# Two fused hops of a graph network: first product a step later, banks of the turns and of the second product exchanged

### What does this kernel compute?

```
h = relu(layernorm(x))
h = proj(expmap0(h))
for W, b in ((W1, b1), (W2, b2)):            # hops 1 and 2, hyperbolic
    mv  = proj(mobius_matvec(W, h))          # h @ W.T, rescaled by tanh / arctanh of row norms
    h   = proj(mobius_add(mv, bias))
    xt  = logmap0(h)
    agg = segment_sum(edge_weight * xt[src], dst)
    h   = hyp_act(proj(expmap0(agg)))        # relu between log and exp maps
x = x + h
h = relu(layernorm(x))                       # hop 3
m = concat(edge_attr_0 * h[src], edge_attr_1 * h[src]) @ W.T + b
x = x + segment_sum(m, dst)
```

### What does the change do?

`Plan` is made with `after=2`, so that a group's chain starts two steps after its last turn instead of one, and everything behind it (second product, sums, end of the plan) moves a step. `multiply` and `take_product` of a quad move a step as well. The turns get two PSUM banks and the second product keeps one; the waits that guard the banks follow. There is one more buffer for turned quads.

```diff
--- before.py
+++ after.py
@@ -1313,9 +1313,9 @@
     def ps(n, shape):
         return ctx.enter_context(nc.psum_tensor(f"{name}_{n}", shape, F32))
 
-    plan = Plan([3, 4] + [7] * 13)
+    plan = Plan([3, 4] + [7] * 13, after=2)
     PARTS = 3
-    RAWS, TURNS, STAGES, XS = 8, 17, 4, 4
+    RAWS, TURNS, STAGES, XS = 8, 18, 4, 4
     nroots = 3 if normed else 2
     LATE = plan.begin[-PARTS]
     BY_DVE = 0 if normed else 2
@@ -1358,9 +1358,9 @@
      z, poly, small, log, f) = (sb(n, [P, GT]) for n in (
          "gap", "var", "clip", "arg", "th", "mag", "dirn", "xy2", "mag2", "pn", "den", "num", "al", "be", "n2", "t1",
          "inv_n", "nn", "inv_den", "z", "poly", "small", "log", "f"))
-    turn_ps = ps("turn_ps", [P, 4 * P])
+    turn_ps = [ps(f"turn_ps{i}", [P, 4 * P]) for i in range(2)]
     prod_ps = ps("prod_ps", [P, 2, 512])
-    again_ps = [ps(f"again_ps{i}", [P, 4 * D]) for i in range(2)]
+    again_ps = ps("again_ps", [P, 4 * D])
     held_ps = ps("held_ps", [P, P + D])
     lane_ps, bias_ps = held_ps[:, 0:P], held_ps[:, P:P + D]
 
@@ -1444,9 +1444,9 @@
             else:
                 wait_landed(pe, q)
 
-            at_least(pe, taken, q)
+            at_least(pe, taken, q - 1)
             for r in range(4):
-                last = pe.transpose(turn_ps[:, r * P:(r + 1) * P], raw_quad(q)[:, r * D:(r + 1) * D], c.ident[:, :])
+                last = pe.transpose(turn_ps[q % 2][:, r * P:(r + 1) * P], raw_quad(q)[:, r * D:(r + 1) * D], c.ident[:, :])
             last.then_inc(turned_ps, 1)
 
         def multiply(q):
@@ -1461,10 +1461,10 @@
         def multiply_again(p):
             pe.wait_ge(taken, p + 1)
 
-            at_least(pe, scaled, min(p - 1, LATE))
-            at_least(pe, late_scaled, p - 1 - LATE)
+            at_least(pe, scaled, min(p, LATE))
+            at_least(pe, late_scaled, p - LATE)
             for r in range(4):
-                last = pe.matmul(again_ps[p % 2][:, r * D:(r + 1) * D], turned[p % TURNS][:, r * P:(r + 1) * P],
+                last = pe.matmul(again_ps[:, r * D:(r + 1) * D], turned[p % TURNS][:, r * P:(r + 1) * P],
                                  c.w_t[layer][:, 0:D], start=True, stop=True)
             last.then_inc(multiplied_again, 1)
 
@@ -1501,7 +1501,7 @@
         for step in range(plan.steps):
             if early is not None and step == 2:
 
-                banks = (sum_ps[0], sum_ps[1], again_ps[0])
+                banks = (sum_ps[0], sum_ps[1], again_ps)
                 pe.wait_ge(rel_ready, 1)
                 for j in range(PAIRS):
                     for b in range(BLK):
@@ -1509,8 +1509,8 @@
                 last.then_inc(rel_ps, 1)
             if early is not None and step == plan.back[0]:
                 pe.wait_ge(listed, 1)
-            if 1 <= step <= NQ:
-                multiply(step - 1)
+            if 2 <= step <= NQ + 1:
+                multiply(step - 2)
             for n in plan.at(plan.seg, step):
                 sum_up(n, numbers.pop(n))
             if step < NQ:
@@ -1525,7 +1525,7 @@
             act.wait_ge(turned_ps, q + 1)
 
             at_least(act, multiplied_again, q - TURNS + 1)
-            act.activation(turned[q % TURNS][:, :], turn_ps[:, :], ACT.Copy if normed else ACT.Relu).then_inc(taken, 1)
+            act.activation(turned[q % TURNS][:, :], turn_ps[q % 2][:, :], ACT.Copy if normed else ACT.Relu).then_inc(taken, 1)
 
         def lift(q):
             par, k = place(q)
@@ -1566,7 +1566,7 @@
             act.wait_ge(late_factors, plan.group[p] - plan.group[LATE] + 1)
             at_least(act, added, p - RING + AHEAD + 1)
             for r in range(4):
-                last = act.activation(ring_quad(p)[:, r * D:(r + 1) * D], again_ps[p % 2][:, r * D:(r + 1) * D], ACT.Copy,
+                last = act.activation(ring_quad(p)[:, r * D:(r + 1) * D], again_ps[:, r * D:(r + 1) * D], ACT.Copy,
                                       scale=facs[par][:, k + r:k + r + 1])
             last.then_inc(late_scaled, 1)
 
@@ -1634,8 +1634,8 @@
                     evict(n)
             if not normed and step < NQ:
                 square(step)
-            if 1 <= step <= NQ:
-                take_product(step - 1)
+            if 2 <= step <= NQ + 1:
+                take_product(step - 2)
             if normed and step < NQ:
                 square(step)
 
@@ -1776,7 +1776,7 @@
                               bank[:, :].rearrange("p (q r) -> p q r", r=4))
             yield
             for w in range(WILD):
-                last = v.tensor_tensor(third[:, w], again_ps[0][:, :].rearrange("p (q r) -> p q r", r=4), early.pick[:, w], ALU.mult)
+                last = v.tensor_tensor(third[:, w], again_ps[:, :].rearrange("p (q r) -> p q r", r=4), early.pick[:, w], ALU.mult)
             yield from link(last)
             yield from link(v.tensor_reduce(third_rel[:, :, :], third[:, :, :, :], X, ALU.add))
             yield from link(v.tensor_scalar(c.rel[:, :, 8:8 + WILD].rearrange("p q w -> p w q"), third_rel[:, :, :], -1.0, None, ALU.add))
@@ -1836,7 +1836,7 @@
             par, k = place(p)
             dve.wait_ge(multiplied_again, p + 1)
             at_least(dve, added, p - RING + AHEAD + 1)
-            v.tensor_tensor(tiles(ring_quad(p)), tiles(again_ps[p % 2][:, :]), over(facs[par][:, k:k + 4], D),
+            v.tensor_tensor(tiles(ring_quad(p)), tiles(again_ps[:, :]), over(facs[par][:, k:k + 4], D),
                             ALU.mult).then_inc(scaled, 1)
 
         def add_bias(p, r):
```

### What does the profiler show before the change?

The page is one execution under the profiler, slowest core; times in us unless marked ns, Lnnn a source line. Parts: engine busy times, 40 slices in busy tenths (PEclk is TensorE's granted clock), DMA queues, the critical chain, the costliest instruction groups (busy, mean ns, idle before and its releaser), DMA issues. The chain is left out here.

```text
span 1885.8 us, 40567 instructions
## 1 busy us (share of the span) xinstructions
PE 1408.1 (75%) x10014; PEld 1282.0 (68%) x10014; DVE 1581.5 (84%) x6059; ACT 1343.1 (71%) x6481; POOL 1134.1 (60%) x1204
## 2 busy tenths in 40 slices
PE   1366888888887737688788878774158898888887
PEld 1256788888887637587777777764146787777776
DVE  5665999999996526589999999898259999999998
ACT  0489899999995336699999989986245565555551
POOL 3577777777740067777777766000477777777750
PEclk8578999999998957799999999998579999999999
DMA  2122333333331221134555545336324556655654
GB/s 57 41 60 75 90 105 107 105 107 107 104 87 51 73 66 54 53 95 113 145 150 143 141 135 146 91 105 181 94 75 131 155 158 161 162 157 154 164 145 130
DMA packets 302424, 211.00 MB, mean 112 GB/s; under 512 B 29448, under 2 KB 283207, under 8 KB 302167
## 3 DMA queue, kind: packets, MB, share of 16 engines
q1 hardware_dynamic: 264248, 130.25, 24.8%
q0 software_dynamic: 37920, 77.74, 15.3%
HBM read 130.62 MB, written 77.25 MB: 110 GB/s over the span
## 5 line engine op out<-in xcount | busy, mean ns | idle before, releaser
L2026 POOL DMA_INDIRECT ec_raw<-x,src_col x391 | 369.9, 946 | 280.9 <-issue 278.8
L1430 POOL DMA_INDIRECT eb_raw<-sums,src_col x391 | 376.5, 963 | 250.4 <-issue 233.7
L1430 POOL DMA_INDIRECT early_raw<-in_x,src_col x383 | 363.7, 950 | 127.3 <-issue 120.3
L2065 PE MATMUL ec_sum_ps<-ec_ring,ec_select 128*128 x1568 | 219.9, 290 | 47.1 <-DVE ec_stage L2215 37.1
L2065 PEld LDWEIGHTS ec_sum_ps<-ec_ring,ec_select 128*128 128x128 f32 x1568 | 196.7, 196 | 83.8 <-issue 77.2
L1482 PE MATMUL eb_sum_ps<-eb_ring,eb_select 128*128 x1568 | 219.4, 291 | 43.6 <-issue 31.3
L1482 PEld LDWEIGHTS eb_sum_ps<-eb_ring,eb_select 128*128 128x128 f32 x1568 | 199.5, 202 | 58.5 <-issue 55.2
L1482 PE MATMUL ea_sum_ps<-ea_ring,ea_select 128*128 x1568 | 208.0, 285 | 15.9 <-DVE ea_select L1832 6.1
L1482 PEld LDWEIGHTS ea_sum_ps<-ea_ring,ea_select 128*128 128x128 f32 x1568 | 194.6, 199 | 21.8 <-issue 20.2
L2099 ACT ACTIVATE ec_turned<-ec_turn_ps 128x512 f32<-128x512 f32 x98 | 58.5, 597 | 193.1 <-PE ec_turn_ps L2042 193.1
L1457 PE MATMUL ea_prod_ps<-w_t,ea_turned 128*128 128x129 f32 x784 | 122.6, 304 | 94.4 <-ACT ea_turned L1528 83.3
(11 more groups left out here) (322 smaller groups left out, 3992.8 us busy)
## 6 DMA issues: line engine op xcount, KB each, us to landing
sums<-ea_stage SPq DMA_DIRECT2D x98, 256.0 KB
x<-eb_stage SPq DMA_DIRECT2D x98, 256.0 KB
ec_stage<-x SPq DMA_DIRECT2D x196, 128.0 KB
eb_x_in<-in_x SPq DMA_DIRECT2D x97, 256.0 KB
out<-ec_stage SPq DMA_DIRECT2D x97, 256.0 KB
early_raw<-in_x,src_col POOLq DMA_INDIRECT x391, 2.4
eb_raw<-sums,src_col POOLq DMA_INDIRECT x391
ec_raw<-x,src_col POOLq DMA_INDIRECT x391
```

What stands on the lines that cost most here:

```text
L1430: nc.gpsimd.indirect_dma_start(out=raw[:, at * D:(at + 1) * D], out_offset=None, in_=source, in_offset=bass.IndirectOffsetOnAxis(ap=c.src_ ...
L2026: nc.gpsimd.indirect_dma_start(out=raw[:, at * D:(at + 1) * D], out_offset=None, in_=x2, in_offset=bass.IndirectOffsetOnAxis(ap=c.src_col[ ...
L2065: return pe.matmul(sum_ps[n % 2][:, r * D:(r + 1) * D], select[n % 2][:, 2 * r + j, :], ring[:, bass.ds(where, D)], **flags)
```

### What were the times without the change?

| | before |
|---|---|
| median of 3 | 1894.55 us |
| profiled execution, its own time | 1887.48 us |
| profiled execution, span | 1885.8 us |
| DVE busy | 1581.5 us (84%) |
| PE busy | 1408.1 us (75%) |
| ACT busy | 1343.1 us (71%) |
| POOL busy | 1134.1 us (60%) |

### Did it help?

Change in run time: -0.49%.

The changed kernel takes 1880.18 us (median of 11, 1875.79 to 1886.59) beside 1889.0 us for the kernel before in the same series (median of 11). The ratio is 0.9951, with a 95% interval of 0.9939 to 0.9963: faster by 0.49%, or 9 us. The profiled execution has a span of 1874.1 us, beside 1885.8 us before, so the two traces differ by 11.7 us; the one after is of the fastest of its eleven executions.

A forecast was written before the change was run, and what follows sets the result against it. The prediction took VectorE to set the pace in both hops, with GpSimd's gathers a second limit in hop 1. From 1894.5 us it took 10 and 8 us won back and added 8 us for two steps: 1884.5, predicted 1885 us (1869 to 1898).

The forecast's parts named there:

- With the product a step later the copy is long done: Both hops: TensorE's first product no longer waits for ScalarE's copy, 34.7 us in hop 1 and 49.2 us in hop 2.
- VectorE sets the pace in both hops: One mask per step on VectorE: 5.0 us a step in hop 1, with GpSimd level, and 5.6 us in hop 2.
- TensorE's wait is mostly off the path; what reaches VectorE are its waits for the second product: TensorE's next work, the sum, needs VectorE's mask; VectorE's own waits are 17.6 us in hop 1, 10.2 us in hop 2.
- Hop 1 wins back about half, 8 us, because the gathers hold it: Hop 1: GpSimd's gathers, four in 5.0 us, are a second limit, so only about half, 8 us, comes back.
- the 17.6 us of waits: Hop 1: VectorE's waits for the second product in the trace before, from which the 8 us were forecast.
- Hop 2 wins back nearly all of its 10 us: Hop 2: nearly all of VectorE's 10.2 us of waits for the second product comes back, counted as 10 us.
- The 10.2 us: Hop 2: VectorE's waits for the second product in the trace before, from which the 10 us were forecast.
- Each added step costs 4 us, 8 us in all: One more step per hop's plan: 3.3 us at a hop's end, up to 5 us at its head, counted as 4 us.
- The single bank of the second product costs nothing: Steady state: VectorE's scaling frees the bank first in a step while TensorE has a sum and a turn; no cost.

### Why the time came out as it did, and where the forecast was off

The forecast was 1885 us (1869 to 1898), a net gain of about 10 us; 1880.18 us was measured, beside 1889.0 us for the kernel before in the same series, so 9 us or 0.49%. The direction and the net size held. The split between the hops did not: by the forecast's terms about 4 us net were forecast for hop 1 and 6 us for hop 2, and with the change in one hop alone they measured 7.8 us and nothing. That the sum still came out near 10 us is luck, as one error made up for the other. The forecast also started from 1894.5 us, a median of three; from the 1889.0 us of the series its own terms give 1879 us.

**The main cause.** In hop 1 TensorE's first product stood at the head of each step and waited for ScalarE's copy of that step, and TensorE's work behind it came late. With the product and its norms a step later (and the plan with them), and the banks left alone, the kernel took 1883.86 us, ratio 0.9959; the plan's step alone took 1897.19 us, ratio 1.0041. Moving the product and its norms is thus worth 13 us by the medians (15.5 by the ratios), and the two added steps cost 6 to 8 us (6.5 by the medians, 7.8 by the ratio). In the trace of the changed kernel VectorE's waits for the second product in hop 1, up to 560 us, fell from 30.3 to 13.8 us and its waits for gathers rose from 11.6 to 25.7 us. With all others its waits from the first turn of the hop to its last sum fell from 79.2 to 70.2 us, and that stretch became 9.0 us shorter. ScalarE's waits for the first product fell too, from 15.2 to 4.0 us; since the product and its norms were moved together, which of the two waits carries the gain is argued and not shown.

In the kernel's order a product that waits holds the sum, the turn and the second product behind it. In the trace of the kernel before, the product of one step stood for 1.36 us, and the sum followed it:

```profile
409.86 1.06 PE L1467 MATMUL ea_again_ps<-w_t,ea_turned 128*128 128x128 f32 x8
412.27 1.16 PE L1457 MATMUL ea_prod_ps<-w_t,ea_turned 128*128 128x129 f32 x8 [1.36 <-ACT ea_turned L1528]
413.27 1.95 PE L1482 MATMUL ea_sum_ps<-ea_ring,ea_select 128*128 x16
```

The Trainium skill has the rule behind it on the page "PSUM — Partial Sum Buffer", in "Engine vs sequencer instructions": matmuls start and complete in program order. The rows above agree.

**With the product a step later the copy is long done.** Only in part. TensorE's waits for the copy fell from 34.7 to 8.0 us in 300 us of hop 1, but its whole idle time in front of the product fell only from 41.1 to 32.8 us: 24.3 us have no releaser in the profile, and no run shows what they are.

**VectorE sets the pace in both hops.** True for hop 2: in the kernel before VectorE was busy for 351.19 of the 356.30 us from 860 us to the last turn, 98.6%.

```profile
320.00:573.30 253.30, 215.60 (x1798) 206.60 (x1799) 239.56 (x974) 246.29 (x1185) 173.03 (x183) 0.99 0.36 100
...
860.00:1216.30 356.30, 288.76 (x2270) 267.95 (x2271) 351.19 (x1442) 336.26 (x2003) 231.68 (x239) 0.99 0.49 135
```

(Columns: stretch, length, then busy us and count of PE, PEld, DVE, ACT, POOL, then granted clock, DMA share, GB/s.) In hop 1 it was too simple: ScalarE was busy for 246.29 of 253.30 us (97%) and VectorE for 239.56 (95%), and each waited for products of TensorE, ScalarE 15.2 us up to 560 us. There no single engine set the pace, and with the change both waited less for products.

**TensorE's wait is mostly off the path; what reaches VectorE are its waits for the second product.** Right as far as it goes: in 300 us of hop 1 alone TensorE's waits for the copy fell by 26.7 us, and the whole kernel gained 9 us. But a wait of VectorE that goes is not yet time won either. In both hops its waits for gathers grew by nearly as much as those for the second product shrank (14.1 us beside 16.5 us in hop 1, 9.6 us beside 10.6 us in hop 2).

**Hop 1 wins back about half, 8 us, because the gathers hold it.** Too little. First, the 17.6 us of waits were counted from 150 us on; before that the trace had 12.7 us more, in four waits at the head of the hop, of which 4.7 us went:

```profile
DVE ea_ring L1839 <- PE ea_again_ps L1467: 12.7, 4, 5.9
```

Second, the gathers do hold hop 1, but they were not what ended it. The last one started at 547.6 us before and at 547.7 us after, and between 547.4 and 548.8 us in every other run but that with the plan as before and the product later. The engines behind it trailed: the last turn came 25.9 us after the last gather, now 15.0 us. With the whole change in hop 1 alone the ratio was 0.9959, 7.8 us net; with half of what the two added steps cost, an estimate, the gross gain is about 12 us, where 8 were forecast. And the limit is now close, as VectorE's waits for gathers there rose to 25.7 us.

**Hop 2 wins back nearly all of its 10 us.** This step failed. With the whole change in hop 2 alone the ratio was 1.000 (0.9988 to 1.0012), so only about what the added step costs was won back, some 4 us by the same estimate, where 10 were forecast. The waits did go, but not the idle time. The 10.2 us were counted from 760 us on, and over the whole hop there were 20.1 us; 9.5 us were left in the changed kernel and 10.5 us with hop 2 alone changed. In their place VectorE's waits for gathers rose from 49.4 to 59.0 and 59.4 us. The two together were 69.5 us before, 68.5 us in the changed kernel and 69.9 us with hop 2 alone. With the plan's step alone the waits for gathers in hop 2 were already 58.4 us, so this rise comes with the added step. In the stretch at 98.6% VectorE had at most 5.1 us of idle time left to win, 3.4 us of it waits for the second product. TensorE went on waiting, at a new place: the product found `prod_ps` still being read by ScalarE, 22.4 us in 440 us, and the sums waited 34.8 us where they had waited 25.8 us. The last turn of hop 2 moved up 7.2 us against its first, but the tail behind it grew from 87.1 to 91.3 us, with 4.6 us more of VectorE's work in it: work was put off, not saved. That tail, in windows of the same columns, before:

```profile
1216.30:1303.40 87.10, 64.08 (x460) 59.18 (x458) 76.45 (x267) 78.26 (x426) 0.00 (x0) 0.92 0.42 115
```

And after:

```profile
1200.40:1291.70 91.30, 66.09 (x491) 60.49 (x489) 81.08 (x287) 83.36 (x458) 0.00 (x0) 0.96 0.44 120
```

In the traces of single executions the length of hop 2 varies by 3 us and more for the same code (625.3 us with both hops changed, 631.8 us with hop 2 alone), so the 3.0 us by which it is shorter in the changed kernel's trace (628.3 to 625.3 us) are no finding.

On the page "Perfetto Trace Analysis", in "Optimization Strategy", the Trainium skill advises to look for the gaps of the engine that is being optimized inside the regime of interest, and to find what blocks it there. The two hops are such regimes. These traces add that a gap has to be followed to what fills it: VectorE's idle time fell by 9.0 us in hop 1, and in hop 2 its waits for the second product and for gathers together stayed at 69.5 us to within 1 us.

**Each added step costs 4 us, 8 us in all.** Right in sum: the plan alone cost 7.8 us by its ratio. How that divides between the hops is not shown.

**The single bank of the second product costs nothing.** Not contradicted: with the banks alone exchanged the ratio was 0.9999 (0.9988 to 1.001). The single bank of the second product and the second bank of the turns were always exchanged together, so what is shown is that the two cancel or are both worth nothing. With the product later, too, the kernel with the banks as before (0.9959, 0.9943 to 0.9975) is not told apart from the whole change (0.9951).

One thing the forecast did not ask is whether the added step was needed. It is: with the product later and the plan as before the kernel took 1960.94 us, ratio 1.037, as VectorE stood 40.8 us in hop 1 and 43.2 us in hop 2 at the start of its chains, where the code waits for the last norms of a group.

### What carries over to other kernels?

When a stage is moved a step later in a software pipeline, everything that reads its result has to be moved too: here the added steps cost 6 to 8 us, and leaving them out cost 81 (1960.94 beside 1880.18 us). What the removed wait gives back has to be weighed against that price in each regime by itself. Where a source paces a stage, ask how far the consumer trails it at the end: the lag (25.9 us here) can be won back although the source's end does not move by a tenth of a us. Price a wait over its whole stretch, head and tail included, and ask what the engine will wait for once that wait is gone: the idle time that is left counts, not the one wait.
